# Splitting the f32 projections of an attention kernel into halves in neighbouring slots

**Profiler page.** One profiled execution on the slowest core, in us unless ns is written; L12 is line 12 of the kernel. 1 busy time (PEld: TensorE's weight loads), 2 busy tenths in 40 slices (PEclk: granted clock), 3 DMA queues, 4 the chain that ended last, 5 costly groups with the idle time before them and its releaser, 6 DMA issues. The chain is left out here.

```text
span 1496.0 us, 38366 instructions
## 1 busy us (share of the span) xinstructions
PE 1433.1 (96%) x13021; PEld 1047.0 (70%) x13021; DVE 1214.9 (81%) x3509; ACT 874.9 (58%) x1907; POOL 722.8 (48%) x1133
## 2 busy tenths in 40 slices
PE   7889999999999999999999999999999888999995
PEld 4566777777777777777777777777777555777773
DVE  6677888888888888888888888888888773888886
ACT  3356776776767776677777766777776632222220
POOL 4113444544454445444555445555554331566665
PEclk9999999999999999999999999999999999999998
DMA  7998666666766666666666666667777313454641
GB/s 144 172 232 196 116 114 109 112 115 113 115 113 112 116 118 113 115 115 117 113 111 115 114 113 112 114 114 117 113 109 108 105 31 125 152 162 161 194 126 38
DMA packets 253411, 183.32 MB, mean 123 GB/s; under 512 B 29446, under 2 KB 251849, under 8 KB 253216
## 3 DMA queue, kind: packets, MB, share of 16 engines
q1 hardware_dynamic: 232976, 165.14, 57.7%
q10 hardware_dynamic: 13328, 12.00, 2.9%
q0 software_dynamic: 6912, 3.73, 1.3%
HBM read 55.78 MB, written 38.04 MB: 63 GB/s over the span
## 5 line engine op out<-in xcount | busy, mean ns | idle before, releaser
L1026 DVE TENSOR_REDUCE mx<-bank 128x2 f32<-128x512 f32 (+1 forms) x768 | 509.4, 671 | 125.2 <-PE bank L1508 102.6
L764 ACT ACTIVATE pt<-bank 128x512 f32<-128x512 f32 x768 | 436.4, 596 | 147.5 <-PE bank L1435 130.7
L1471 PE MATMUL bank<-xnT,weff 128*128 128x256 f32 x1024 | 247.6, 385 | 1.3 <-ACT xnT L856 0.8
L551 POOL TENSOR_TENSOR parts<-rest,parts 128x512 bf16<-128x512 f32 x128 | 149.4, 1167 | 194.5 <-ACT parts L781 194.5
L1471 PEld LDWEIGHTS bank<-xnT,weff 128*128 128x128 f32 x1024 | 187.5, 191 | 26.2 <-ACT xnT L856 1.0
L1511 PE MATMUL bank<-stack 96*128 96x256 bf16 x1024 | 197.2, 274 | 7.2 <-DVE mx L1026 7.0
L1433 PE MATMUL bank<-stack 128*128 128x256 bf16 x1024 | 196.1, 272 | 1.8 <-ACT pt L764 1.8
L1511 PEld LDWEIGHTS bank<-stack 96*128 96x128 bf16 x1024 | 85.3, 97 | 94.2 <-issue 47.8
L775 ACT ACTIVATE parts<-bank,bqk 128x256 bf16<-128x256 f32 x256 | 106.4, 467 | 67.0 <-PE bank L1471 64.8
L1662 PE MATMUL bank<-eT,ew 128*128 128x320 f32 x512 | 143.3, 433 | 0.8 <-ACT eT L898 0.8
L1435 PE MATMUL bank<-tri,identb 128*128 128x226 bf16 x512 | 133.5, 261 | 0.0
(11 more groups left out here) (169 smaller groups left out, 2692.9 us busy)
## 6 DMA issues: line engine op xcount, KB each, us to landing
stack<-parts SPq DMA_DIRECT2D x384, 128.0 KB, 4.6
stack<-parts SPq DMA_DIRECT2D x768, 64.0 KB, 2.6
slots_scratch<-zeros ACTq DMA_DIRECT2D x16, 650.0 KB, 5.6
xr<-x SPq DMA_DIRECT2D x32, 256.0 KB
out<-obuf SPq DMA_DIRECT2D x32, 256.0 KB, 3.2
ew<-w_gate SPq DMA_DIRECT2D x32, 256.0 KB, 3.9
ew<-w_up SPq DMA_DIRECT2D x32, 256.0 KB, 4.8
ew<-w_down SPq DMA_DIRECT2D x32, 256.0 KB, 4.2
```

Of the source, the lines that this page charges most:

```text
L551: pool.tensor_tensor(parts[:, j, 2, :], rest[:, j % 2, :], parts[:, j, 1, :], ALU.subtract).then_inc(lo_ready, 1)
L764: act.activation(pt[:, u % PTR, :], S2[u % 2][:, :], ACT.Exp).then_inc(p_ready, 1)
L1026: dve.reduce_max(dst, src, AX.X).then_inc(s1_read, 1)
L1471: last = pe.matmul(bank[:, t * WIN:(t + 1) * WIN], weff[:, b, c, qk * D + t * P:qk * D + (t + 1) * P], xnT[:, par, c, :], start=(c == 0), ...
```

**Old kernel.**

- time, median of 3 runs: 1499.58 us (1499.39 to 1502.19)
- span of the profiled execution: 1496.0 us
- TensorE busy: 1433.1 us, 96%
- VectorE busy: 1214.9 us, 81%
- ScalarE busy: 874.9 us, 58%
- GpSimd busy: 722.8 us, 48%

**Computes.**

```python
# layer 1: attention with local windows of 128 and global windows of 256, 16 heads of 16
h = layernorm(x)
local  = window_attention(h @ proj_local,  Wl_in, bl_in, Wl_out, bl_out, 128)
glob   = window_attention(h @ proj_global, Wg_in, bg_in, Wg_out, bg_out, 256)
w = softmax(fusion_w)
x = x + layernorm(layernorm_affine(w[0] * local + w[1] * glob, ln_gamma, ln_beta))
# layer 2: top-1 of 32 experts with a capacity of 320 rows, silu(g) * u, down
h = layernorm(x)
x = x + layernorm(h + accepted * gate * expert_top1(h))
# window_attention: softmax(q k^T / 4 + mask), with mask = triu(ones, 1), added
```

**Modification.** Each of the eight f32 projections is cut in two halves, and the table HALVES gives the two slots of each: for q and k the two halves of the output rows, for v the two halves of the contraction, for op the two pairs of matmuls of each accumulation. The slots of the other work on TensorE, ScalarE and VectorE are moved, GpSimd does the low part of p1 behind `inv_std(1)`, and the filler matmuls of step 1 stand in 11 slots in place of 18. Uses of the two PSUM banks are sorted by PE_AT as before, and cs and p2 change places in that order. In the late steps, `op` follows HALVES also where PE_LATE has other slots.

```diff
--- before.py
+++ after.py
@@ -282,9 +282,11 @@
 
 
         TR_USES = [("mT_g", 2, mT_ready[1], 1, 0), ("op", 3, f_ready, 1, 0), ("mT_l", 1, mT_ready[0], 1, 0)]
-        PE_AT = {"xnT": 0, "p0": 2, "x2T": 3, "mT_g": 4, "p1": 5, "lg": 5, "op0": 7, "op1": 9, "p2": 11, "cs": 14, "mT_l": 13, "p3": 15, "v0": 17, "v1": 20, "g3": 1, "g0": 5, "g1": 12, "g2": 18}
-        ACT_AT = {"xnT": 0, "xn2": 1, "p0": 2, "mT_g": 4, "x2T": 4, "mid0": 5, "p1": 5, "o_norm": 5, "mid1": 9, "gate": 10, "p2": 11, "f1": 14, "mid2": 14, "mT_l": 14, "p3": 15, "mid3": 17, "v0": 17, "z": 22, "v1": 20, "norm0": 18}
-        DVE_AT = {"split_g": 0, "p0": 3, "fold_g1": 4, "p1": 7, "top": 7, "f": 9, "split_l": 8, "p2": 12, "route": 14, "fold_l0": 10, "p3": 16, "fold_l1": 15, "stats_x": 16, "stats_y": 17, "fold_g0": 22, "stats_x1": 23, "moments_x1": 0, "u3": 1, "u0": 6, "u1": 13, "u2": 18}
+        HALVES = {"p0": (2, 3), "op0": (6, 7), "op1": (8, 9), "p1": (10, 11), "p2": (13, 14), "p3": (15, 16), "v0": (17, 19), "v1": (20, 21)}
+        PE_AT = {"xnT": 0, "g3": 1, "x2T": 4, "mT_g": 4, "g0": 5, "lg": 5, "g1": 12, "cs": 12, "mT_l": 13, "g2": 18,
+                 **{name: halves[0] for name, halves in HALVES.items()}}
+        ACT_AT = {"xnT": 0, "xn2": 1, "p0": 3, "mT_g": 4, "x2T": 4, "mid0": 5, "o_norm": 6, "p1": 11, "gate": 12, "mid1": 13, "mT_l": 13, "p2": 14, "f1": 15, "p3": 16, "mid2": 17, "norm0": 18, "mid3": 19, "v0": 20, "v1": 21, "z": 22}
+        DVE_AT = {"moments_x1": 0, "split_g": 0, "u3": 1, "p0": 4, "fold_g1": 4, "stats_x": 5, "u0": 6, "top": 7, "split_l": 8, "fold_l0": 9, "f": 10, "p1": 12, "u1": 13, "route": 13, "p2": 15, "fold_l1": 16, "p3": 17, "stats_y": 18, "u2": 18, "fold_g0": 22, "stats_x1": 23}
 
         LATE = NW + 1
         PE_LATE = (PE_AT, {**PE_AT, "g3": 1, "x2T": 4, "op0": 3, "op1": 4, "lg": 5, "cs": 14}, {**PE_AT, "g3": 1, "x2T": 2, "op0": 3, "op1": 4, "lg": 5, "cs": 14})
@@ -588,9 +590,10 @@
                     residual(f, par)
                 if a:
                     low_part(0, a)
-                    low_part(1, a)
                 if d:
                     inv_std(1, d)
+                if a:
+                    low_part(1, a)
                 if d and num(s) < LATE:
                     wait(pool, n1_ready, d)
                     pool.tensor_tensor(ybuf[:, :, :], fbuf[:, :, :], gamma_row[:, :].unsqueeze(1).to_broadcast([P, 2, D]), ALU.mult
@@ -1460,26 +1463,28 @@
                                                  pt[:, (u0 + 4 * half + h4) % PTR, kb * WIN:(kb + 1) * WIN], start=(kb == 0), stop=(kb == 1))
                 last.then_inc(pv_full, 1)
 
-            def project(j, a, s, par):
-
-                if num(a) == 0 and j == 3:
-                    keep_warm(8)
-                wait_read(pe, PJ_USES, f"p{j}", s, 2)
+            def project(j, t, a, s, par):
+
+                if t == 0:
+                    if num(a) == 0 and j == 3:
+                        keep_warm(8)
+                    wait_read(pe, PJ_USES, f"p{j}", s, 2)
                 bank, b, qk = pj_bank(f"p{j}"), j // 2, j % 2
-                for t in range(2):
-                    for c in range(2):
-                        last = pe.matmul(bank[:, t * WIN:(t + 1) * WIN], weff[:, b, c, qk * D + t * P:qk * D + (t + 1) * P],
-                                         xnT[:, par, c, :], start=(c == 0), stop=(c == 1))
-                last.then_inc(pj_full, 1)
-
-            def project_v(q, b, s, par):
-                wait_read(pe, PJ_USES, f"v{q}", s, 2)
-                if num(b) == 0:
-                    pe.wait_ge(v_fold_out, 4)
                 for c in range(2):
-                    last = pe.matmul(pj_bank(f"v{q}")[:, :], xnT[:, par, c, q * P:(q + 1) * P], weff[:, :, c, 2 * D:3 * D],
-                                     start=(c == 0), stop=(c == 1))
-                last.then_inc(v_full, 1)
+                    last = pe.matmul(bank[:, t * WIN:(t + 1) * WIN], weff[:, b, c, qk * D + t * P:qk * D + (t + 1) * P],
+                                     xnT[:, par, c, :], start=(c == 0), stop=(c == 1))
+                if t == 1:
+                    last.then_inc(pj_full, 1)
+
+            def project_v(q, c, b, s, par):
+                if c == 0:
+                    wait_read(pe, PJ_USES, f"v{q}", s, 2)
+                    if num(b) == 0:
+                        pe.wait_ge(v_fold_out, 4)
+                last = pe.matmul(pj_bank(f"v{q}")[:, :], xnT[:, par, c, q * P:(q + 1) * P], weff[:, :, c, 2 * D:3 * D],
+                                 start=(c == 0), stop=(c == 1))
+                if c == 1:
+                    last.then_inc(v_full, 1)
 
             def keep_warm(n):
 
@@ -1578,11 +1583,12 @@
                     if a and k == at["p0"]:
                         wait(pe, xnT_ready, a)
                     for j in range(4):
-                        if a and k == at[f"p{j}"]:
-                            if num(s) == 0:
+                        if a and k in HALVES[f"p{j}"]:
+                            t = HALVES[f"p{j}"].index(k)
+                            if num(s) == 0 and t == 0:
                                 pe.wait_ge(w_fold_out, (2, 2, 4, 4)[j])
-                            project(j, a, s, par)
-                            if num(s) == 0 and j < 2:
+                            project(j, t, a, s, par)
+                            if num(s) == 0 and j < 2 and t == 1:
                                 fold_weights(1, j)
                     if f and k == at["cs"]:
 
@@ -1608,24 +1614,25 @@
                             last = pe.matmul(TR[:, q * D:(q + 1) * D], OnT[:, 1, 1, q * P:(q + 1) * P], wo[:, 3, :], start=False, stop=(q == 1))
                         last.then_inc(o_full, 1)
                     for q in range(2):
-                        if d and num(s) < NW + 2 and k == at[f"op{q}"]:
-                            if q == 0:
+                        if d and num(s) < NW + 2 and k in HALVES[f"op{q}"]:
+                            half = HALVES[f"op{q}"].index(k)
+                            if q == 0 and half == 0:
                                 wait_read(pe, TR_USES, "op", s, 1)
                                 if s[0] is None and s[1] == 3:
                                     pe.wait_ge(const_dve, 2)
                                 wait(pe, onT_ready[0], d, 2, 1)
                                 wait(pe, onT_ready[1], d, 2, 1)
-                            for n in range(4):
+                            for n in range(2 * half, 2 * half + 2):
                                 last = pe.matmul(TR[:, q * D:(q + 1) * D], OnT[:, n // 2, n % 2, q * P:(q + 1) * P], wo[:, n, :],
                                                  start=(n == 0), stop=(n == 3))
-                            if q == 1:
+                            if q == 1 and half == 1:
                                 last.then_inc(o_full, 1)
                     if b and k == at["mT_l"]:
                         maxima_T(0, b, s)
                     for q in range(2):
-                        if b and k == at[f"v{q}"]:
-                            project_v(q, b, s, 1 - par)
-                    if num(s) == 1 and 2 <= k < 20:
+                        if b and k in HALVES[f"v{q}"]:
+                            project_v(q, HALVES[f"v{q}"].index(k), b, s, 1 - par)
+                    if num(s) == 1 and k in (1, 4, 5, 6, 7, 8, 9, 12, 18, 22, 23):
                         keep_warm(1)
                     if b:
                         row_scores(k, b, 1 - par)
```

**Predicted.** The prediction took TensorE to bound the attention stretch: 1499.6 us, less 14 for gaps, plus 5 for f32/bf16 changes and 2 for the last steps, gave 1492.6, forecast as 1493 us, range 1472 to 1516.

**Outcome.** Change in run time: +0.79%.

The changed kernel takes 1510.49 us (median of four runs, 1508.03 to 1512.79), the kernel before 1499.49 us beside it (median of four): the ratio is 1.0079, with a 95% interval of 1.0061 to 1.0097. It is 11 us slower, where 1493 us was forecast.

A forecast was written before the change was run, and what follows sets the result against it.

The forecast's parts named there:

- TensorE is the limit, and only gaps can be won: Attention stretch, 300 to 1140 us: TensorE waits only 5.1 us of 840; with every matmul kept, only gaps and waits change.
- 0.45 us won per window, 14 us in all: Gaps of TensorE in each attention window: 0.2 to 0.6 us won, likeliest 0.45, or 14 us over 31 windows.
- The wait in slot 1: TensorE waits there for an exponential every window, 3.7 us in 23 waits; of a 0.55 us gap, 0.3 counted as lost.
- The slot more for the x2T transposes: The x2T transposes on TensorE get one slot more, counted within the 0.2 to 0.6 us won per window.
- Eight more changes between f32 and bf16, 5 us: Projection halves on TensorE: 0.02 us allowed for each of eight more changes between f32 and bf16, 5 us cost.
- 2 us for the last steps, whose tables no longer pull the output projections forward: Last loop step with output projections: VectorE waits in its slot 6 for slot 9, about 2 us cost.
- The way to slower: ScalarE's end of the list, with norm0 behind GpSimd's subtraction: mid2 in slot 17 ahead of norm0, v's evictions in 20 and 21: slot 1's wait grows 0.8 us per window, 1518 us.

**Why the prediction was wrong.**

**The main cause.** The change gave a new order to lists that run strictly in order, and put something late ahead of something that TensorE needed soon. The main cause is the place of one norm in ScalarE's list: with it moved by one slot, and nothing else, the changed kernel fell from 1.0079 (1.0061 to 1.0097) to 1.0029 (1.0016 to 1.0042) of the time before. The first two of the three places below are shown; what the third cost the whole kernel is not. Taking the three away together gave 0.9971 (0.9959 to 0.9982). Each alone gave 0.0050, 0.0032 and 0.0027, 0.0109 in sum, as against 0.0108 for all (differences of ratios that were measured on different chips, each uncertain by 0.002 to 0.003, so that the sum's fit is partly luck).

1. *A norm that waits for GpSimd ahead of an exponential, about 7.5 us.* This is the largest part. In ScalarE's list the norm of xn2 (the rows from which the experts are chosen) stood in slot 1, ahead of slot 2's exponential, before the change too. There TensorE did the transposes of xn2 (x2T) in slot 3, which need the norm itself, and the exponential was ready by the time that they were done (in one step with a late norm, 0.35 us ahead of slot 4's scores). The change put these transposes into slot 4, behind scores that wait for that exponential. So the norm's wait now held up the scores, and the exponential and the scores then lay between the norm and the transposes. With the norm moved behind the exponential all 26 steady steps (steps 5 to 30, each from the first transposes of one step to those of the next) took 36.27 or 36.28 us, where the changed kernel's have a median of 36.34 and run up to 36.75 when GpSimd's part comes late and the norm with it. In the kernel before the same move gave 1.0001 (0.9989 to 1.0013).
2. *A PSUM bank taken again too soon, about 4.8 us.* In the changed kernel p1 and p2 are neighbours in one bank. Before the change they were not: the projections' two banks alternate in the order of the list, and when cs (the expert counts) moved ahead of p2 there, p2 fell from the other bank onto p1's. A projection in halves holds its bank from its first half in one slot until VectorE has read it two slots on; with p1 in slots 10 and 11, p2 in slot 13 came too early. p1 one slot earlier shortened the steady step by 0.19 us, from 36.34 to 36.15. Putting p2 one slot later instead pushed the wait on to v0, and the step grew to 36.52. Whether putting cs back behind p2 would have done as well was not run.
3. *Two copies ahead of p1's rest in the first step, about 4 us by the times, but hardly clear of noise.* The rest of p1 moved from VectorE's slot 7 to 12, and so behind two copies of 1.22 us that were made in slot 8. ScalarE and then TensorE waited for it, p2 by 2.70 us, and step 0 took 19.91 us. With the copies put behind it the step took 15.98 us. But four other kernels with the same wait took 18.2 us for step 0, and by the start of step 5 the kernel with the copies moved (179.8 us) is no earlier than two that left them in place (179.7 and 179.9). That step 0 loses 2.2 us or more to the copies is shown; that the whole kernel does is not.

The end, 2.4 us longer, belongs to the first cause and to the clock that fell behind its wait. There TensorE waited 2.3 us for an exponential behind a late norm. With the norm moved the end is 375.4 us long, against 378.7 in the changed kernel and 376.3 before; in a kernel with the same wait whose granted clock stayed at 1.00 it is 377.5.

The Trainium skill states in "PSUM — Partial Sum Buffer", section "Engine vs sequencer instructions", that the queues of ScalarE, VectorE and GpSimd are strict FIFO. The trace agrees: the exponential whose scores were ready at 804 us began at 806.28, right behind the norm that stood ahead of it.

**The steps of the prediction.**

- *TensorE is the limit, and only gaps can be won.* Right in the main: its matmuls were the same but for seven fillers, and the two losses shown are waits and gaps of TensorE.
- *0.45 us won per window, 14 us in all.* This step failed. The wait in slot 1 was to shrink, as half of v1 then fills slot 21; it kept its 0.55 us from the group ahead, before and after, and from the masks of slot 22 to the scores of slot 1 TensorE took 2.41 us in place of 2.47, a gain of 0.06 us. Slots 22, 23 and 0 stayed as bare as before; that this is why was not tested. The slot more for the x2T transposes was counted as a gain. It brought the largest loss, as said above: a later slot puts an operation behind the waits of all that then stand ahead of it. In sum the steady window lost 0.23 us, from 36.11 to 36.34.
- *Eight more changes between f32 and bf16, 5 us.* Right in kind, too large: of the eight projections, the six in global slots lost about 0.014 us each to the split (for q and k, two halves of 0.877 us on average against 1.740 for the whole), the two in local slots nothing (0.861 against 1.724). That sums to about 0.08 us in a step, or 2.5 us in 31. It leaves out p2's first half, which stands ahead of the transposes of the maxima and takes 0.09 us more.
- *2 us for the last steps, whose tables no longer pull the output projections forward.* There is no such cost. In the one late step that does the output projection in these halves, it stood in the ordinary slots before, too; the table was misread.
- *The way to slower: ScalarE's end of the list, with norm0 behind GpSimd's subtraction.* It named ScalarE waiting for GpSimd, but at the wrong end of the step. From slot 22 to slot 1 TensorE lost no more than before (2.41 us against 2.47); the wait that grew was behind the other norm, in slots 1 to 4. That the time lies inside the stated range, near the 1518 us of this way, is luck.

**What the halves are worth.** With whole projections in the changed slots a steady step took 36.45 us, with halves 36.34, though the times of the two kernels cannot be told apart. With all three places mended the kernel with halves takes 36.08 us a step against 36.11, and steps with a late norm are no longer than others (the mean is 36.08 against 36.23). It took 1493.49 us, which is the time forecast for the change as it stands. That is chance: the step won 0.03 us and not 0.45. How its 0.29% divide among halves, moved slots and the start was not tried further.

**What to carry to other kernels.**

In a schedule of fixed slots, moving an operation changes what every in-order list puts ahead of it. Before moving one, go through what now stands ahead of it on its engine, and through what that waits for; put operations that wait for a slow engine behind those whose inputs are already there. Splitting an operation holds its buffer for longer, so the next use of the same bank has to be moved away by as much, and the use behind that one checked too.

**What the runs showed of the hardware.**

An f32 projection costs the same in one piece or two to within 0.02 us: 1.74 us for its eight recorded matmuls of 256 columns, 0.88 for four of them. The profile records two such matmuls for each f32 one of the kernel, so the 1.74 us are 1024 columns of the kernel's own, while two bf16 matmuls of 256 columns take 0.22 us: per column, f32 takes four times as long. But neighbours matter: in the global slots a group of masks takes 0.10 us ahead of other scores, 0.19 ahead of the transposes of the maxima or of the value matmuls.

A wait of TensorE can cost twice, by itself and by the clock, but it does so only in some executions. In step 0 of the changed kernel, after the wait of 2.70 us, eight filler matmuls took 3.04 us from start to start of the next group, and the granted clock from 30 to 32 us was 0.50, the lower of the two levels, 1.2 GHz in place of 2.4. With the same wait and only the norm moved, the same eight took 1.72 us at a clock of 1.00. Of the six kernels with this wait the clock fell in two, where step 0 took 19.9 us, and stayed in four, where it took 18.2. The column is the granted clock, behind the five engines' busy times: first the changed kernel, then the one with the norm moved.

```profile
30.00:32.00 2.00, 2.00 (x6) 0.73 (x5) 0.88 (x2) 0.84 (x2) 0.00 (x0) 0.50 1.16 120
30.00:32.00 2.00, 2.00 (x11) 1.19 (x10) 0.88 (x2) 0.84 (x2) 0.00 (x0) 1.00 1.18 126
```

The wait of 2.3 us at the end, around 1203 us, shows the same. Of the four kernels with it the clock fell behind it in three, whose end took 378.7 or 378.8 us, and stayed at 1.00 in one, whose end took 377.5: first the changed kernel, then the one with the copies moved.

```profile
1205.00:1210.00 5.00, 5.00 (x73) 3.99 (x74) 1.90 (x11) 3.19 (x7) 0.27 (x1) 0.82 0.02 5
1205.00:1210.00 5.00, 5.00 (x73) 4.28 (x66) 1.90 (x11) 2.91 (x6) 1.27 (x1) 1.00 0.02 5
```
